# A four-layer attention kernel on one core: one loop order replaced by a written order for each engine

**Trace summary.** How to read it: one execution, slowest core, us unless ns; L and a number is a source line. 1 busy time by engine, 2 the same in 40 slices (tenths; PEclk the granted TensorE clock), 3 DMA queues, 4 the chain that set the end, 5 groups by cost and what they waited for, 6 DMA issues and landing times.

```text
span 130.8 us, 3857 instructions
## 1 busy us (share of the span) xinstructions
PE 112.2 (86%) x1510; PEld 84.7 (65%) x1510; DVE 84.2 (64%) x196; ACT 76.4 (58%) x228; POOL 66.1 (51%) x118
## 2 busy tenths in 40 slices
PE   6887999999999999999989997954589668667990
PEld 4565999998777777767668885441345445555890
DVE  5867657645224355588878722869699999970081
ACT  0446267788974656749796735153516565598620
POOL 8302626999810321330038888813264668869700
PEclk9998699999999999999999999999855999999999
DMA  3960000000000000000000033433474550000046
GB/s 86 330 194 0 0 5 0 3 3 3 0 5 0 5 0 0 5 0 0 0 0 0 7 116 85 129 94 83 102 108 116 91 57 5 0 5 5 5 137 184
DMA packets 15521, 6.43 MB, mean 49 GB/s; under 512 B 9360, under 2 KB 14864, under 8 KB 15504
## 3 DMA queue, kind: packets, MB, share of 16 engines
q1 hardware_dynamic: 13744, 4.66, 15.5%
q10 hardware_dynamic: 1760, 1.53, 4.2%
HBM read 4.61 MB, written 1.57 MB: 47 GB/s over the span
## 4 chain that ended last, share of the span: by engine, by line
PE 57%; DVE 28%; POOL 4%; DMA 4%; issue 2%; ACT 2%; POOLq 1%; ACTq 0%; DVEq 0%
PE bank L769 11%; PE bank L714 9%; DVE prob L607 8%; DVE negmax L605 7%; DVE inv L614 6%; PE bank L733 5%; PE bank L753 5%; DMA x_all<-in_x_dram 4%; PE bank L698 4%; PE bank L766 3%; POOL prob L368 3%; PE bank L705 3%; PE bank L835 3%; PE bank L743 2%; PE bank L780 2%
## 5 line engine op out<-in xcount | busy, mean ns | idle before, releaser
L429 ACT ACTIVATE prob<-bank,negmax 128x256 f32<-128x256 f32 (+1 forms) x48 | 19.3, 409 | 13.8 <-DVE negmax L567 10.1
L368 POOL TENSOR_TENSOR prob<-prob,inv 128x512 f32<-128x512 f32 x16 | 16.3, 1042 | 14.3 <-DVE inv L617 14.3
L485 ACT ACTIVATE prob<-prob 128x512 f32<-128x512 f32 x16 | 10.1, 631 | 17.9 <-DVE prob L607 17.9
L769 PE MATMUL bank<-probT,v 128*128 128x256 f32 x64 | 17.0, 388 | 0.4 <-issue 0.4
L714 PE MATMUL bank<-packed,xT 128*128 128x128 f32 (+1 forms) x96 | 16.0, 292 | 0.2 <-ACT prob L429 0.2
L595 DVE SCALAR_TENSOR_TENSOR xT<-bank,packed,xT 128x256 f32<-128x256 f32 x16 | 7.7, 484 | 12.6 <-PE bank L769 7.8
L804 PE MATMUL bank<-packed,prob 128*128 128x128 f32 x64 | 10.9, 302 | 5.4 <-POOL prob L368 3.5
L714 PEld LDWEIGHTS bank<-packed,xT 128*128 128x128 f32 x96 | 13.6, 197 | 2.1 <-issue 1.2
L794 PE MATMUL bank<-kdiag,qT 64*32 64x256 f32 x256 | 10.5, 444 | 5.2 <-ACT probT L489 1.8
L359 POOL TENSOR_TENSOR probT<-turned,packed 128x256 f32<-128x256 f32 x8 | 4.9, 612 | 17.8 <-DVE turned L589 17.8
L769 PEld LDWEIGHTS bank<-probT,v 128*128 128x128 f32 x64 | 11.1, 190 | 3.4 <-issue 2.4
(11 more groups left out here) (102 smaller groups left out, 233.4 us busy)
## 6 DMA issues: line engine op xcount, KB each, us to landing
kdiag<-k_rows SPq DMA_DIRECT2D x28, 64.0 KB, 2.3
out_dram<-x_all SPq DMA_DIRECT2D x8, 128.0 KB, 2.0
x_all<-in_x_dram SPq DMA_DIRECT2D x2, 256.0 KB, 4.1
x_all<-in_x_dram ACTq DMA_DIRECT2D x2, 256.0 KB, 5.4
vdiag<-v_rows SPq DMA_DIRECT2D x8, 64.0 KB, 3.0
packed<-in_pack_dram ACTq DMA_DIRECT2D x1, 321.0 KB, 5.7
k_rows<-kT SPq DMA_DIRECT2D x4, 64.0 KB, 1.8
kdiag<-k_rows ACTq DMA_DIRECT2D x4, 64.0 KB, 2.9
```

Source lines behind the costliest of these rows:

```text
L368: nc.gpsimd.tensor_tensor(p, p, inv[g][:, t, :].unsqueeze(2).broadcast_to([128, HEADS, KEYS]), ALU.mult)\
L429: last = nc.scalar.activation(prob[g][:, t, 0:keys], psum("scores", layer, g)[:, keys * t:keys * t + keys], ACT.Exp, bias=negmax[g][:, t, ...
L485: nc.scalar.activation(prob[g][:, t, :], prob[g][:, t, :], ACT.Exp).then_inc(s_exp3, 1)
L769: last = mm(ps[:, 0:TOK], vals[:, k, 0:C], probT[g][:, 0, TOK * k:TOK * k + TOK], start=k == 0, stop=k == TILES - 1)
```

**Old kernel.**

- time, 3 runs: 134.31 us median, 131.98 to 135.54
- span of the profiled execution, first to last instruction: 130.8 us
- PE busy: 112.2 us (86%)
- DVE busy: 84.2 us (64%)
- ACT busy: 76.4 us (58%)
- POOL busy: 66.1 us (51%)
- mean granted clock of TensorE: 0.961

**Task.**

```python
# layer 0: group norm (16 groups), then attention over 256 tokens
q, k, v = hf @ wq + bq, hf @ wk + bk, hf @ wv + bv
attn = softmax(einsum('bnc,bmc->bnm', q, k) * C ** -0.5)
x = h + einsum('bnm,bmc->bnc', attn, v)
# layer 1: attention within each row of 16 positions, 16 channels for q and k
scores = einsum('bhwd,bhvd->bhwv', relu(x @ Wq + bq), relu(x @ Wk + bk))
x = gamma * einsum('bhwv,bhvc->bhwc', softmax(scores), x @ Wv + bv) + x
# layer 2: attention over 256 tokens, 16 channels for q and k
x = gamma * (softmax((x @ Wb) @ (x @ Wc).T) @ (x @ Wd)) + x
# layer 3: 8 heads of 16 channels; keys and values from a 3x3 average pool (64 tokens)
xp = avg_pool_3x3_s2_same(x)
# q from x, k and v from xp, reshaped (not transposed) into heads
attn = softmax(einsum('bnd,bmd->bnm', qt, kt) / 4)
out = einsum('bnm,bmd->bnd', attn, vt) @ w_o + b_o + x
```

**Modification.** The shared sequence and its round of banks go. Each of the five engines gets a text of its own (`TENSOR_ORDER` and so on) that lists its steps as name:image; TensorE's also gives each tile its bank or banks (`@42` for two banks), and the steps of different images and layers are interleaved unevenly. Semaphores that counted over all images become one for each image. The warming matmuls of the start become part of the order: 16 + 9 + 3 + 3 + 12 instead of 16 + 2 + 2 + 2 + 4 + 4. There are three key diagonals instead of two; the first is cleared by VectorE and the other two by GpSimd, the value diagonals are cleared at the start instead of after layer 0's scaling, and all copies into the diagonals are issued by SyncE. The residual of layer 3 is turned without a bias straight into the bank of the output projection, which accumulates on it; the bias is added by VectorE as it reads the bank, and neither GpSimd's `xb` nor ScalarE's copy into `y` is left.

```diff
 IMAGES_AT_ONCE = 2
 BIG = float(2 ** 100)
-KEY_BUFFERS = 2
+KEY_BUFFERS = 3
 HALVES = 2
...
+TENSOR_ORDER = """
+warm:16 xT:0@0 warm:9 xT:2@1 xT:4@2 warm:3 mean:0@3 xT:6@4 warm:3 var:0@3 fuse:0@4 warm:12 mean:4@4 qk0:0@3 v0:0@2
+qk0:1@0 scores0:0@3 qk0:2@1 var:4@0 qk0:3@4 v0:3@0 scores0:1@2 scores0:3@4 v0:1@0 qk0:4@5 scores0:2@1 scores0:4@3
+v0:4@0 qk0:6@5 qk0:5@6 v0:5@2 scores0:6@5 qk0:7@2 scores0:5@0 probT0:1@2 v0:2@4 probT0:0@3 o0:1@2 o0:0@3 scores0:7@2
+probT0:4@3 qk1:0@1 v1:0@4 v1:1@6 scores1:0@1 scores1:1@7 o0:4@3 probT0:2@0 v0:7@1 probT0:3@7 v0:6@4 o0:2@0 o1:0@4
+probT0:5@7 o1:1@0 o0:3@4 o0:5@0 qk2:0@4 qk1:2@5 qk1:4@3 scores2:0@42 scores1:2@5 scores1:3@3 scores1:5@0 v2:1@1
+probT0:7@7 v1:2@2 v2:0@6 probT2:1@4 o0:7@7 probT0:6@5 v1:3@4 o2:1@1 o1:3@4 o1:2@6 probT2:0@7 scores1:4@4 qk2:2@6
+o2:0@7 scores2:2@60 v1:5@4 v2:2@7 o0:6@1 v1:4@2 kv3:0@4 o1:5@1 o1:4@2 q3:0@0 probT2:3@1 qk2:4@2 qk1:6@6 probT2:2@1
+scores2:4@24 v2:3@6 o2:2@1 o2:3@6 scores1:6@1 scores1:7@2 q3:1@4 scores3:0@60 scores3:1@41 v1:7@2 kv3:2@6 v2:5@7
+v1:6@5 probT2:5@2 probT2:4@7 o1:7@5 o1:6@4 o2:5@1 qk2:6@4 v2:4@5 q3:3@2 scores2:6@41 o2:4@5 v2:7@0 q3:2@2 scores3:3@45
+scores3:2@02 kv3:4@1 probT2:6@7 v2:6@6 probT2:7@3 o2:6@6 o2:7@3 probT3a:0@6 q3:4@5 q3:7@3 probT3b:0@5 probT3a:1@0
+q3:5@2 x3:2@4 kv3:6@3 scores3:5@27 scores3:4@15 q3:6@3 x3:5@2 probT3a:3@6 probT3b:3@0 probT3b:1@6 pv3:0@1 pv3:3@0
+pv3:1@6 probT3b:2@5 probT3a:2@3 scores3:6@07 scores3:7@36 probT3b:5@5 pv3:2@0 x3:3@5 probT3a:4@1 y3:2 probT3b:4@0
+x3:4@7 y3:3 probT3a:5@1 pv3:4@0 pv3:5@1 x3:1@6 x3:0@3 y3:1 y3:4 y3:5 y3:0 probT3b:6@6 probT3a:6@7 x3:6@3 probT3a:7@5
+x3:7@4 probT3b:7@7 pv3:6@5 pv3:7@7 y3:6 y3:7
+"""
+SCALAR_ORDER = """
+xT:4 xT:6 fuse:0 norm:0 norm:2 norm:1 v0:0 norm:3 v0:3 norm:4 norm:7 exp0:0 v0:1 norm:6 norm:5 exp0:1 exp0:3 v0:5 v0:4
+exp0:4 probT0:1 v0:2 probT0:0 exp0:2 qk1:0 probT0:4 exp0:5 exp1:0 exp1:1 v1:0 probT0:2 v0:6 probT0:3 v1:1 probT0:5
+v0:7 exp0:6 exp0:7 qk2:0 qk1:2 qk1:4 exp2:1 exp2:0 probT0:7 exp1:3 exp1:2 probT2:1 v2:1 probT0:6 v1:3 v1:2 v2:0
+probT2:0 exp1:5 qk2:2 exp1:4 exp2:3 v1:5 v1:4 kv3:0 exp2:2 probT2:3 qk2:4 v2:2 qk1:6 probT2:2 v2:3 exp2:4 exp2:5 q3:0
+exp1:6 q3:1 exp1:7 exp3a:0 kv3:2 v1:7 v2:5 v1:6 exp3a:1 probT2:5 exp3b:1 qk2:6 probT2:4 q3:3 v2:4 exp3b:0 exp2:6 q3:2
+v2:7 exp2:7 kv3:4 probT2:6 v2:6 probT2:7 exp3a:3 exp3b:3 q3:4 exp3b:2 q3:7 exp3a:2 q3:5 kv3:6 probT3b:0 probT3a:0
+exp3a:5 probT3a:1 probT3a:3 probT3b:3 probT3b:1 exp3b:5 exp3a:4 q3:6 exp3b:4 pv3:3 pv3:0 pv3:1 probT3a:2 probT3b:2
+probT3b:5 pv3:2 exp3a:6 exp3b:6 probT3a:4 probT3b:4 probT3a:5 exp3a:7 exp3b:7 pv3:4 pv3:5 probT3b:6 probT3a:6
+probT3a:7 probT3b:7 pv3:6 pv3:7
+"""
+VECTOR_ORDER = """
+clear_keys:0 moments:1 moments:0 moments:3 moments:2 own:0 mean:0 moments:4 var:0 moments:7 moments:6 shift:0
+moments:5 own:4 qk0:0 mean:4 qk0:1 prepare:0 var:4 max0:0 qk0:3 shift:4 max0:1 qk0:2 qk0:4 max0:3 max0:2 max0:4 qk0:6
+inv0:1 qk0:5 inv0:0 qk0:7 max0:5 inv0:3 inv0:4 o0:1 o0:0 inv0:2 max1:0 max1:1 turn1:0 turn1:1 inv0:5 max0:6 o0:2 o1:0
+max0:7 o1:1 o0:3 o0:5 o0:4 inv0:7 max2:1 max2:0 scale2:1 inv0:6 max1:2 max1:3 turn1:3 turn1:2 scale2:0 o0:7 o1:3 o1:2
+o2:1 max1:5 turn1:5 max1:4 o2:0 turn1:4 max2:3 max2:2 o0:6 scale2:3 o1:5 kv3:0 o1:4 scale2:2 max2:4 max2:5 o2:2
+scale2:4 o2:3 max1:6 scale2:5 turn1:6 max1:7 scores3a:0 turn1:7 scores3a:1 scores3b:1 o1:7 o1:6 sums3:1 o2:5 kv3:2
+scores3b:0 max2:6 max2:7 o2:4 sums3:0 scale2:6 scale2:7 scores3a:3 scores3b:3 o2:6 scores3a:2 o2:7 scores3b:2 sums3:3
+sums3:2 kv3:4 kv3:6 scores3a:5 scores3a:4 scores3b:5 scores3b:4 sums3:5 sums3:4 scores3a:6 scores3b:6 scores3a:7
+scores3b:7 sums3:6 sums3:7 y3:1 y3:4 y3:3 y3:0 y3:5 y3:2 y3:6 y3:7
+"""
+POOL_ORDER = """
+clear_values:0 clear_keys:2 deviation:0 gate:0 clear_keys:1 deviation:4 row:0 row:1 row:3 scale0:1 row:4 scale0:0
+row:5 row:2 scale0:4 scale0:3 scale0:2 spread:0 scale0:5 spread:1 row:6 row:7 scale0:7 scale0:6 spread:3 spread:2
+pool:1 spread:5 pool:0 spread:4 pool:2 pool:3 spread:7 spread:6 pool:5 pool:4 share3a:1 share3a:0 share3b:0 pool:6
+pool:7 share3a:3 share3b:1 share3a:2 share3b:3 share3b:2 share3a:5 share3b:5 share3a:4 share3b:4 share3a:6 share3b:6
+share3a:7 share3b:7
+"""
+SYNC_ORDER = """
+keys_out:0 keys_in:0 values_out:0 values_in:0 keys_out:2 keys_in:2 values_out:2 values_in:2 keys_out:4 keys_in:4
+keys_out:6 keys_in:6 values_out:4 values_in:4 values_out:6 values_in:6 store:1 store:0 store:5 store:2 store:4 store:3
+store:6 store:7
+"""
+
+def steps_of(order):
+
+    return [(token.partition(":")[0], int(token.partition(":")[2].partition("@")[0]), token.partition("@")[2]) for token in order.split()]
...
-        oT, y, xb = [qT[g][:, 0, :] for g in range(IMAGES)], x_in, [qT[g][:, 1, :] for g in range(IMAGES)]
+        oT, y = [qT[g][:, 0, :] for g in range(IMAGES)], x_in
         bank = [ctx.enter_context(nc.psum_tensor(f"bank{b}", [128, 512], f32)) for b in range(BANKS)]
 
 
 
 
-        steps = [("norm", 0, 0), ("qk", 0, 4), ("v", 0, 2), ("scores", 0, 2), ("scale", 0, 2), ("probT", 0, 3), ("o", 0, 3)]
-        steps += [("qk", 1, 1), ("v", 1, 1), ("scores", 1, 2), ("turn", 1, 2), ("o", 1, 2)]
-        steps += [("qk", 2, 1), ("v", 2, 1), ("scores", 2, 3), ("scale", 2, 2), ("probT", 2, 2), ("o", 2, 2)]
-        steps += [("pool", 3, 1), ("q", 3, 3), ("kv", 3, 0), ("scores3", 3, 5), ("share3", 3, 2), ("probT3", 3, 2),
-                  ("xb", 3, 1), ("pv", 3, 1), ("x", 3, 2), ("y", 3, 6)]
-        due, start = [], 0
-        for n, (kind, layer, distance) in enumerate(steps):
-            start += distance
-            for g in range(IMAGES):
-
-                if kind != "kv" and (kind, layer) not in (("qk", 1), ("qk", 2)):
-                    due.append((start + g, -n, kind, layer, g))
-                elif g % 2:
-                    due.append((start + g, -n, kind, layer, g - 1))
-        sequence = [task[2:] for task in sorted(due)]
-        sequence.insert(sequence.index(("qk", 1, 0)), ("setup", 1, 0))
-        sequence.insert(sequence.index(("qk", 0, 1)), ("group var", 0, HALF))
-        sequence.remove(("kv", 3, 0))
-        sequence.insert(sequence.index(("q", 3, 0)) + 1, ("kv", 3, 0))
-
-
-        order = [("xT", 0, 0), ("xT", 0, 2)]
-        order += [("xT", 0, 4), ("group mean", 0, 0), ("xT", 0, 6), ("group var", 0, 0)]
-        order += [("group mean", 0, HALF)]
-        parts_of = {"scores3": ("scores0", "scores1"), "probT3": ("probT0", "probT1"),
-                    "norm": (), "scale": (), "turn": (), "pool": (), "setup": (), "xb": (), "share3": ()}
-        for step, layer, g in sequence:
-            if (step, layer) == ("scores", 2):
-                order += [(step, layer, g), (step, layer, g + 1)] if g % 2 == 0 else []
-            else:
-                order += [(kind, layer, g) for kind in parts_of.get(step, (step,))]
-        place = {tile: n for n, tile in enumerate(order)}
+        tensor_steps = steps_of(TENSOR_ORDER)
+        tiles_of_step = {"scores2": lambda g: [("scores2", g), ("scores2", g + 1)], "scores3": lambda g: [("scores3a", g), ("scores3b", g)],
+                         "x3": lambda g: [("y3", g)]}
+        place, uses = {}, [0] * BANKS
+        for step, g, banks in tensor_steps:
+            for tile, b in zip(tiles_of_step.get(step, lambda n: [(step, n)])(g), banks):
+                uses[int(b)] += 1
+                place[tile] = int(b), uses[int(b)]
...
+        def begin(pe, tile, g):
+
+            b, n = place[tile, g]
+            if n > 1:
+                pe.wait_ge(drained[b], n - 1)
+            return bank[b]
...
             def place_keys(i):
 
-                if i == 0:
-                    sp.wait_ge(s_zero, QUARTERS + IMAGES // PAIR)
-                if i >= KEY_BUFFERS:
-                    for t in range(TILES):
-                        wait_filled(sp, f"scores{t}", 3, PAIR * (i - KEY_BUFFERS) + PAIR - 1)
+                if i < KEY_BUFFERS:
+                    sp.wait_ge(s_zero_keys[i], 1)
+                else:
+                    for g in range(PAIR * (i - KEY_BUFFERS), PAIR * (i - KEY_BUFFERS) + PAIR):
+                        wait_filled(sp, "scores3a", g)
+                        wait_filled(sp, "scores3b", g)
                 sp.wait_ge(s_keys_out[i], 16)
-                for c in range(SHARED if i == 0 else HEADS):
-                    place_chunk(sp, i, c)
+                for c in range(HEADS):
+                    to = kdiag[i % KEY_BUFFERS][DH * c:DH * c + DH, c % HCHUNKS, :, :]
+                    sp.dma_start(to.rearrange("e m n -> e (m n)"), k_dram[i]).then_inc(s_keys[i], 16)
 
...
-            for n in range(EARLY, QUARTERS - LATE):
-                clear_kdiag(nc.gpsimd, n)
...
-                if step == "xb":
-
-                    wait_filled(pool, "scores1", 3, g)
-                    nc.gpsimd.tensor_scalar(xb[g], xT[g][:, :], part["bo3"], None, ALU.add).then_inc(s_xb, 1)
...
+            for step, g, _ in steps_of(POOL_ORDER):
+                if step == "deviation":
```

(220 more changed lines are left out.)

545 lines of the change are left out of this document (237 added, 308 removed).

**Effect.** Run time went down by 6.9%.

The kernel after takes 125.06 us (median of 4 runs, 123.38 to 127.18) against 134.03 us for the kernel before; the ratio is 0.9313 with a 95% interval of 0.9228 to 0.9398. It is faster by about 7%.

The account below looks back on a forecast made before the run. The prediction took TensorE to bound the kernel to about 81 us, then VectorE until 115.7, then a 15 us tail. It summed 134.3 - 6 (overlap, net) - 4 (tail) = 124 us, between 119 and 131.

Parts of the forecast that it names:

- Two limits, one after the other: Whole kernel: TensorE sets the pace to about 81 us, then VectorE, about 4.0 us per image, 32 for eight, until 115.7.
- The overlap: Last-layer scores of images 0 to 3 moved under TensorE's saturated stretch: 8 to 10 us hidden, some 3 back, net 6.
- TensorE's early work pushed later: Early layers: with uneven lists now and then waiting for a bank or neighbour, it gives back some 3 us.
- The third clear: On GpSimd: the third key diagonal costs one more clear of 3.5 us, which lies early.
- The tail: End of span: GpSimd's bias add and ScalarE's copies go, residual already in the bank, image 6's shares earlier; about 4 us less.
- image 6's shares run under image 7's sums: In the tail: image 6's shares start under image 7's sums, counted within the about 4 us less.
- The way to the other side: All engines: fixed lists fit other durations, engines stall, TensorE's clock falls; near 137 us, chance 0.06 for slower by over 2%.

**Why the prediction was right, and which of its steps missed.**

The forecast was 124 us, between 119 and 131, and faster; measured were 125.06 us against 134.03, a ratio of 0.931. The main cause of the gain is that VectorE does much of its last-layer work on images 0 to 3, 4.0 us each, while the other images are still in the earlier layers: 12.6 us of it lies before the last update of layer 2, and none did before. With these four images' scores held until layer 2 was over, the kernel took 142.8 us, at least 17.8 more than the kernel after and more than the kernel before. The second cause is that six of the eight output projections are made before the last probabilities arrive: with all eight put last the kernel took 129.3 us, and its tail was 4.2 us longer. The two are not to be added up to the gain of 9 us, since the new order also costs 8.8 us in the early layers, and holding the scores did more than put them back: TensorE's granted clock fell to 0.50 from 100 to 110 us in that run.

**Two limits, one after the other, TensorE up to about 81 us and then VectorE: right.** Before, TensorE was busy for 9.98 of 10 us from 70 to 80 us and VectorE for 5.59; from 90 to 100 us VectorE had 8.74 and TensorE 6.41. After, they have 9.53 and 9.28, then 8.62 and 9.60. One detail was misread: the prediction counted eight images' scores and sums up to 115.7 us. It was seven sums by then; image 7's follow, beside GpSimd's shares of image 6.

**The overlap, part of VectorE's last-layer work under TensorE's full stretch, net 6 us: right in kind, both of its terms too small.** The prediction hid two to two and a half images, 8 to 10 us, and took 3 us back. In the trace of the new lists, read with two key diagonals (124.5 us, the same within 1 us), about three images' work, 12.6 us, is hidden: 8 of 16 maxima, 7 of 16 subtractions and 2 of 8 sums are made by the last update of layer 2. The stretch from there to the last of GpSimd's shares shrank by 14.1 us, from 40.3 to 26.2, and VectorE's idle time in it from 8.4 to 4.2. The early layers end at 89.2 us instead of 80.4, 8.8 us later, where 3 were forecast. The balance is 5.3 us, near the forecast 6; with the bias add's 0.90 us, which the prediction counts in the tail, taken out it is 4.4. That it comes so near is in part luck, two errors that offset each other. The 8.8 us are TensorE's: it is busy for 5.7 us more in this stretch, 4.3 of them the last layer's score matmuls and 1.3 the thirteen added warming matmuls, and idle for 3.1 us more, 2.3 of them one wait for VectorE. The prediction named this cost, TensorE's early work pushed later, and sized it below the score matmuls alone.

**The third clear lies early and costs nothing: wrong.** The third diagonal does cost nothing: with two, the time is within 1 us. But the new list also puts the clear of diagonal 1 between the two halves of the group norm, and that was not in the forecast. There a VectorE scaling of 8 elements lasted 3.60 us instead of 0.17 and ended with GpSimd's clear of 3.51 us, and TensorE waited 2.3 us. With that clear moved to a later place the scaling took 0.17 us again and the kernel 122.75 us, 1.7 less than the same chip gave the kernel with two diagonals and the clear in the norm (124.48), and 0.9 less than the quicker executions of the kernel after (123.7). That the clear holds VectorE is shown; what that costs the kernel, 0.9 or 1.7 us by these two comparisons, is not settled, for the intervals of the ratios overlap (0.9155 to 0.9334 against 0.9311 to 0.9433 and 0.9228 to 0.9398). The prediction looked for the clear on GpSimd's path alone. The Trainium skill, page "SBUF — State Buffer", section "Who interferes with whom", says that VectorE and GpSimd share one pair of ports, that a tensor_scalar can enter a mode that takes the pair when its operands meet certain conditions, and that whoever issues first holds it for the whole instruction and blocks the other. The trace agrees on the blocking for a whole instruction: 3.60 us beside the clear, 0.17 without. On who was first it decides nothing, since the record of the scaling starts 0.07 us ahead of the clear's (12.67 and 12.74 us). The same section says that a VectorE instruction with two SBUF inputs contends with a GpSimd instruction that reads SBUF, and not with one that only writes it. With the clear moved, to 47.73 to 51.24 us, the trace agrees here too: VectorE's scaling of layer 1's probabilities, with two SBUF inputs, started beside it at 50.87 us and took its usual 0.23 us.

**The tail, 4 us less through the bias add, the copies and the residual in the bank: the size roughly right, the reason mostly wrong, and so the size is luck.** From the last share to the end the new lists take 7.4 us instead of 10.05, and 0.90 us of bias add is gone between the shares, 3.55 us in all. But the residual change alone, in the old order, took 134.5 us against 133.2, slightly more: all eight projections still came last and each now carried a turning of 0.22 us, and TensorE stopped twice, for 2.3 us in all, just ahead of them. And the old residual in the new lists took 125.3 us, at a ratio of 0.953 against 0.931 with overlapping intervals, so its worth there is from nothing to about 3 us, with a tail of 7.3 us, no longer than with the new residual. What shortened the tail is the place of the outputs: put last again, they stretched it from 7.4 to 11.6 us. That image 6's shares run under image 7's sums, which the prediction counted as a gain, was so before: those shares started at 115.80 us and those sums at 115.64. The prediction named what the tail lost and did not look at what moved out of it.

**The way to the other side,** that lists made for other durations stall every engine and take the clock down, did not happen as a whole. Small pieces of it did: the kernel after has a granted clock of 0.66 from 15 to 20 us, behind VectorE's stall, 0.87 from 40 to 50 us, and 0.66 from 105 to 110 us, behind a stop of TensorE that the last section tells of. And it did happen when the scores of four images were held back in the same lists: 0.67 from 70 to 80 us, 0.50 from 100 to 110, and a time above that of the kernel before.

**What to carry to other kernels.**

When two engines set the pace one after the other, bring forward the second one's work on the first images, and count what the first engine must do earlier for it: here some three images of 4 us left the stretch that VectorE paces, and the early phase ended 8.8 us later. Ask of the tail not only which instructions vanish, but which of the remaining ones can be done while the last result is still on its way; the residual's instructions removed alone gave nothing. That GpSimd is idle doesn't make a big clear on it free: look at what VectorE does beside it.

**What the runs showed of the hardware that was not expected.**

A GpSimd clear of 3.51 us held a VectorE scaling of 128 x 8 elements for its full length. In the first microseconds GpSimd's and VectorE's clears of 128 x 4096 ran beside each other with no such effect (3.52 and 3.47 us).

In every trace of the new lists TensorE stops for 1.9 to 2.5 us in the middle of the value matmuls, where it waits for nothing that the profile shows. With two diagonals, the chain of waits:

```profile
97.77 2.05 PE bank L868 x142
99.82 2.25 issue
102.07 0.27 PE bank L868 x7
```

It falls inside the value matmuls of three images in a row, 192 of them, each with a load of its own. In the kernel before, each image's 64 stand apart and run in 0.75 to 0.77 us without such a stop. In the kernel with the residual change alone, where the last images' come close to each other, two stops of 1.00 and 1.27 us appear. The stop is on the path: with two diagonals VectorE waits 2.47 us behind it for the next image's scores. In the kernel with the clear moved, the granted clock was 0.72 in the stretch right behind it, from 100 to 105 us, and the scores of images 6 and 7 took 2.59 us instead of 1.99 with two diagonals, where it stayed at 1.00. One thing stands beside it in every trace. The queue q8, which the profile lists as "instruction", makes twelve transfers of 0.02 MB; one of them starts at the stop or just ahead of it (99.5 us with two diagonals, 101.9 in the kernel after), and the matmuls go on 2.2 to 2.6 us after that start. The same 2.2 to 2.6 us lie between such a transfer's start and the end of both stops with the residual change alone, and of shorter stops in these matmuls (0.29 and 0.73 us with two diagonals). In the kernel before such transfers pass without a stop. It looks as if TensorE ran out of instructions and waited for the next ones, but that is only argued: no run changed the number of instructions. The cause stays open.
